# Sigmoid attention begun after the first batch; the second batch's mixing moved into its quads

**Profiler page.** How to read it: one execution, slowest core, us unless ns; L and a number is a source line. 1 busy time by engine, 2 the same in 40 slices (tenths; PEclk the granted TensorE clock), 3 DMA queues, 4 the chain that set the end, 5 groups by cost and what they waited for, 6 DMA issues and landing times. The chain is left out here.

```text
span 651.1 us, 12171 instructions
## 1 busy us (share of the span) xinstructions
PE 583.4 (90%) x4427; PEld 350.8 (54%) x4427; DVE 434.0 (67%) x1238; ACT 447.4 (69%) x797; POOL 136.4 (21%) x366
## 2 busy tenths in 40 slices
PE   5799999999999999999988786479999999888893
PEld 4565565655565566655545785333333333367773
DVE  3677766677766776677744286645565667696986
ACT  4677878788787877878855032269999999923331
POOL 0011111110111111111112142202343453330112
PEclk9899999999999999999989998669999999998998
DMA  5000000000000000000001202000000000000000
GB/s 197 1 2 1 0 2 2 2 2 1 1 2 1 1 1 1 2 2 1 2 2 68 91 1 68 0 2 1 1 2 2 1 1 2 3 1 1 17 18 32
DMA packets 4442, 8.66 MB, mean 13 GB/s; under 512 B 896, under 2 KB 2976, under 8 KB 4128
## 3 DMA queue, kind: packets, MB, share of 16 engines
q1 hardware_dynamic: 4384, 7.90, 3.5%
HBM read 6.85 MB, written 1.05 MB: 12 GB/s over the span
## 5 line engine op out<-in xcount | busy, mean ns | idle before, releaser
L298 ACT ACTIVATE a_e<-a_e,a_min 128x1024 f32<-128x1024 f32 (+7 forms) x256 | 195.4, 765 | 37.8 <-DVE a_min L356 37.0
L356 DVE CUSTOM_DVE_ANT_0 a_e<-psum,a_masks 128x1024 f32<-128x1024 f32 (+7 forms) x256 | 179.9, 754 | 40.9 <-PE psum L209 40.9
L224 PE MATMUL psum<-a_e,a_vs 128*64 128x512 f32 (+3 forms) x768 | 142.7, 499 | 5.0 <-POOL a_vs L421 4.2
L962 ACT ACTIVATE z_t<-psum 128x1024 f32<-128x1024 f32 x144 | 135.6, 1043 | 9.2 <-PE psum L831 8.2
L421 POOL TENSOR_TENSOR a_vs<-a_v,a_rec 128x128 f32<-128x128 f32 x128 | 52.1, 407 | 299.4 <-DVE a_rec L364 209.1
L224 PEld LDWEIGHTS psum<-a_e,a_vs 128*64 128x64 f32 x768 | 47.4, 136 | 80.5 <-issue 43.0
L889 PE MATMUL psum<-z_t,m_v 128*32 128x512 f32 (+3 forms) x832 | 78.2, 476 | 1.8 <-DVE z_t L1084 1.4
L209 PE MATMUL psum<-a_qh,a_kh 64*128 64x384 f32 (+3 forms) x384 | 74.3, 382 | 4.2 <-DVE a_min L356 4.2
L209 PE MATMUL psum<-a_qh,a_kl 64*128 64x384 f32 (+3 forms) x384 | 67.0, 342 | 0.0
L209 PE MATMUL psum<-a_ql,a_kh 64*128 64x384 f32 (+3 forms) x384 | 66.8, 342 | 0.0
L672 POOL COPY m_work<-m_work 32x64 f32<-32x64 f32 x120 | 41.0, 342 | 94.7 <-DVE m_work L1103 79.4
(11 more groups left out here) (173 smaller groups left out, 823.6 us busy)
## 6 DMA issues: line engine op xcount, KB each, us to landing
z_t<-in_x_t SPq DMA_DIRECT2D x2, 512.0 KB, 4.8
m_work<-in_x_rows SPq DMA_DIRECT2D x1, 1024.0 KB, 4.7
m_choice<-in_choices SPq DMA_DIRECT2D x1, 1024.0 KB, 6.8
z_t<-in_w SPq DMA_DIRECT2D x2, 512.0 KB
out<-z_t SPq DMA_DIRECT2D x4, 256.0 KB, 2.1
z_t<-in_w_kq SPq DMA_DIRECT2D x1, 896.0 KB, 8.2
z_t<-in_w_v SPq DMA_DIRECT2D x1, 512.0 KB, 5.3
wo<-in_w_o SPq DMA_DIRECT2D x1, 512.0 KB, 8.9
```

The source lines that it names most:

```text
L224: m = pe.matmul(z_acc[h * DH0:(h + 1) * DH0, c0:c1], v_scaled[i][:, h, :], e[h][i][:, c0:c1], start=(PLACE[i] == 0), stop=True, skip_group ...
L298: nc.scalar.activation(e[h][i][:, :], e[h][i][:, :], ACT.Exp, bias=row_min[:, h, i:i + 1], scale=-1.0, accum_out=row_sum[:, h, i:i + 1]).t ...
L356: nc.vector.tensor_tensor_reduce(e[h][i][:, :], scored(s, what, i, h), masks[:, T - w:T], 1.0, LARGEST, ALU.add, ALU.min, row_min[:, h, i: ...
L962: nc.scalar.activation(a[n % RING1][:, 2 * pair:2 * pair + 2, 0:width_of(t)], slot_of(s, t, pair), ACT.Sigmoid, scale=4.0 * DH1 ** -0.5).t ...
```

**Starting point.**

| | us |
|---|---|
| median of three runs | 654.36 (652.73 to 655.0) |
| the profiled execution, its own time | 653.15 |
| its span in the trace | 651.1 |
| TensorE, busy in the span | 583.4 (90%) |
| VectorE, busy | 434.0 (67%) |
| ScalarE, busy | 447.4 (69%) |
| GpSimd, busy | 136.4 (21%) |
| ScalarE line 962, the sigmoids of the attention, 144 of them | 135.6 |

**Computes.**

```python
x = layernorm(x + L0_attn(x))                 # softmax attention, 16 heads of 64

# L0_ffn: mixing with the token before
x_prev = concatenate([zeros, x[:, :-1, :]], axis=1)
xr = mu_r * x + (1.0 - mu_r) * x_prev
xk = mu_k * x + (1.0 - mu_k) * x_prev
r = sigmoid(xr @ W_r.T)
k_act = square(relu(xk @ W_k.T))
x = layernorm(x + r * (k_act @ W_v.T))

# L1_attn: 16 heads of 8
Q, K, V = x_h * sign(bv_q), x_h * sign(bv_k), x_h * sign(bv_v)
attn = where(causal, sigmoid(Q @ K.T * 8 ** -0.5 * 4.0), 0.0)
x = layernorm(x + attn @ V)

# L1_ffn: 8 experts, one for each token, at most 256 places each
x = layernorm(x + experts(x))
```

**Change tried.** The sigmoid attention begins when groups 0 and 1 are split. Groups 2 and 3 are projected and first normalised around that point (their `apply1` runs on GpSimd). Their transposes, key, receptance and value products run inside quads 0 to 3, in the half of the accumulator that is not in use at that tile (`second_batch`); VectorE copies results out of it, does the work that ScalarE did for these groups except the receptance's sigmoid (`late_gates`), and splits them in quad 3. Their `apply2` also runs on GpSimd. The loads are reordered: the first batch's rows and the small tensors come first, the choices and the second batch's rows last. In the work before the attention, group 1 no longer alternates with group 3. `norm_root` loses its last four steps, for all normalisations. In the experts, the first `hidden` is issued one tile earlier, a few steps are shifted by one, and `apply4` of the third group runs at step 4 of the last group instead of step 7. `split_experts` moves from quad 2 to quad 4.

```diff
 def norm_root(nc, pool, norm, g, minus_half):
...
-    nc.gpsimd.tensor_tensor(inverse[:, :], shifted[:, :], minus_half, ALU.pow).then_inc(done, 1)
-    pool.wait_ge(done, before + 2)
-    nc.gpsimd.tensor_tensor(square[:, :], inverse[:, :], inverse[:, :], ALU.mult).then_inc(done, 1)
...
-    nc.gpsimd.tensor_tensor(inverse[:, :], inverse[:, :], square[:, :], ALU.mult).then_inc(norm["inverse_ready"], 1)
+    nc.gpsimd.tensor_tensor(inverse[:, :], shifted[:, :], minus_half, ALU.pow).then_inc(norm["inverse_ready"], 1)
...
-            sp.dma_start(x1[:, :, :], x_rows).then_inc(x_loaded, 16)
+            sp.dma_start(x1[:, 0:NB, :], x_rows[:, 0:NB, :]).then_inc(x_loaded[0], 16)
             sp.dma_start(cols[:, 0:4], columns).then_inc(small_loaded, 16)
-            sp.dma_start(choice[:, :, :, :, :], choices).then_inc(small_loaded, 16)
...
+            sp.dma_start(choice[:, :, :, :, :], choices).then_inc(choice_loaded, 16)
+            sp.dma_start(x1[:, NB:, :], x_rows[:, NB:, :]).then_inc(x_loaded[1], 16)
...
             norm_root(nc, pool, norm1, 2, minus_half)
+            norm_apply(pool, nc.gpsimd, norm1, 2, y1[0], x1[:, rows(2), :], x1_ready)
...
+                if s in (0, 1):
+                    norm_root(nc, pool, norm2, s + 2, minus_half)
+                    norm_apply(pool, nc.gpsimd, norm2, s + 2, y2[s], x2[:, rows(s + 2), :], x2_ready)
...
             pe.wait_ge(w_o_loaded, 16)
+            project(0, 0, 4)
+            project(1, 0, 3)
+            pe.wait_ge(small_loaded, 16 * 4)
+            transpose1(0, bank_b[0])
+            project(1, 3, 4)
+            project(2, 0, 1)
+            key(0, bank_a[0])
+            receptance(0, bank_b[0])
+            project(2, 1, 2)
+            value(0, bank_a[0])
+            transpose1(1, bank_b[1])
+            project(2, 2, 4)
+            key(1, bank_a[1])
+            receptance(1, bank_b[1])
+            pe.wait_ge(gate_ready, 1)
+            transpose2(0, bank_b[0])
+            value(1, bank_a[1])
+            project(3, 0, 1)
+            transpose1(2, bank_b[2])
+            project(3, 1, 3)
+            pe.wait_ge(gate_ready, 2)
+            transpose2(1, bank_b[1])
...
+                if tile_number(s, t) == 0:
+                    pe.wait_ge(y1_ready, GROUPS)
...
+            def second_batch(s, t):
+
+                low, high = acc[:, 0:HALF], acc[:, HALF:]
+                if (s, t) == (0, 2):
+                    key(2, high)
+                if (s, t) == (0, 3):
+                    pe.wait_ge(relu_ready, 3)
+                    receptance(2, high)
+                if (s, t) == (0, 7):
+                    pe.wait_ge(stack_ready, chunk_number(1, ("k", 0)) + 1)
+                    transpose1(3, low)
...
+                if (s, t) == (2, 2):
+                    value(3, high)
+                if (s, t) == (3, 2):
+                    transpose2(2, high)
+                if (s, t) == (3, 3):
+                    pe.wait_ge(x2t_read, 1)
+                    transpose2(3, high)
...
             def weigh(s, t):
...
+                if t == HIGH_HALF_FIRST and s == 0:
+                    pe.wait_ge(receptance_read, 1)
+                if t == HIGH_HALF_FIRST and s == 1:
+                    pe.wait_ge(relu_ready, 4)
+                if t == HIGH_HALF_FIRST and s == 2:
+                    pe.wait_ge(gated_ready, 4)
+                if t == HIGH_HALF_FIRST and s == 3:
+                    pe.wait_ge(x2t_read, 2)
...
-            pe.wait_ge(split_ready, GROUPS)
-            for chunk in CHUNKS:
-                stack(0, chunk)
+            stack(0, ("q", 0))
+            stack(0, ("k", 0))
+            project(3, 3, 4)
+            stack(0, ("q", 1))
+            stack(0, ("k", 1))
...
-            for t in range(NT - BEHIND, NT):
-                weigh(QUADS - 1, t)
+            weigh(QUADS - 1, NT - 2)
+            last_part["hidden"](pe, 0)
+            weigh(QUADS - 1, NT - 1)
...
             split_high(0)
             transposed1(2)
-            relu_and_gates(2)
             split_high(1)
-            transposed1(3)
-            relu_and_gates(3)
-            split_high(2)
-            split_high(3)
...
+                    if (s, t) == (0, 5):
+                        late_gates(2)
+                    if (s, t) == (1, 5):
+                        late_gates(3)
...
             for s in range(QUADS):
...
                 mask(s, 1)
+                if s == 0:
+                    statistics1(3)
+                    late_relu(2, high)
+                if s == 1:
+                    read_receptance(3, high)
+                if s == 2:
+                    gate_values(3, high)
+                if s == 3:
+                    read_turned(2, high)
...
                 mask(s, 2)
+                if s == 0:
+                    read_receptance(2, high)
+                if s == 1:
+                    late_relu(3, high)
+                if s == 3:
+                    read_turned(3, high)
+                    late_split(2)
...
                 mask(s, 3)
+                if s == 3:
+                    late_split(3)
                 turn(s, 0)
+                if s in (0, 1):
+                    late_square(s + 2)
                 if s == 2:
-                    split_experts()
+                    residual2(3)
...
                     stacked(s + 1, ("k", 0))
+                if s == 0:
+                    late_transposed1(3, low)
+                if s == 1:
+                    gate_values(2, low)
                 if s == 4:
+                    split_experts()
                     statistics3(0)
...
                 mask(s, 8)
+                if s == 0:
+                    late_prev(3)
+                    mix(3)
+                if s == 1:
+                    residual2(2)
...
-            if x == 7 and g >= 1:
+            if x == 4 and g >= 1:
                 apply4(g - 1)
```

More of the change, by code:

```diff
@@ L548, in in_work @@
             return work[:, starts[0]:starts[0] + width]
+        y1 = [blocks(in_work()) for _ in range(2)]
         x1 = in_work(B * T).rearrange("p (n d) -> p n d", d=P)
@@ L577, in mix_and_sigmoid_attention @@
         last_part = last_part_in(spare, ctx)
-        x_loaded = sem("x_loaded")
+        x_loaded = [sem(f"x_loaded{b}") for b in range(B)]
+        choice_loaded = sem("choice_loaded")
         small_loaded = sem("small_loaded")
@@ L586, in mix_and_sigmoid_attention @@
         mixed_in = sem("mixed_in")
-        rk_psum = sem("rk_psum")
+        k_psum = sem("k_psum")
+        r_psum = sem("r_psum")
+        receptance_read = sem("receptance_read")
         gate_ready = sem("gate_ready")
@@ L596, in mix_and_sigmoid_attention @@
         x2t_psum = sem("x2t_psum")
+        x2t_read = sem("x2t_read")
         x2t_high = sem("x2t_high")
@@ L734, in _, with project @@
         def _(pe):
-            def project(g, half):
-                for j in range(half * GB // 2, (half + 1) * GB // 2):
+            def project(g, first, last):
+                for j in range(first, last):
                     n = g * GB + j
@@ L743, in project, with transpose1 @@
                                       start=(pair == 0), stop=(pair == PAIRS - 1))
-                if half == 1:
+                if last == GB:
                     m.then_inc(out_ready, 1)
-            def transpose1(g):
+            def transpose1(g, bank):
                 pe.wait_ge(x1_ready, g + 1)
                 for j in range(GB):
-                    m = pe.transpose(bank_b[g][:, j * P:(j + 1) * P], x1[:, g * GB + j, :], ident)
+                    m = pe.transpose(bank[:, j * P:(j + 1) * P], x1[:, g * GB + j, :], ident)
@@ L751, in transpose1, with key, receptance @@
                 m.then_inc(x1t_psum, 1)
-            def receptance_and_key(g):
+            def key(g, bank):
+                pe.wait_ge(mixed_in, 2 * g + 1)
+                pe.matmul(bank, w3[:, 1, :], mixed[1][g % 2], start=True, stop=True).then_inc(k_psum, 1)
+            def receptance(g, bank):
                 pe.wait_ge(mixed_in, 2 * g + 2)
-                pe.matmul(bank_a[g], w3[:, 1, :], mixed[1][g % 2], start=True, stop=True).then_inc(rk_psum, 1)
                 for j in range(GB):
-                    m = pe.matmul(bank_b[g][:, j * P:(j + 1) * P], mixed[0][g % 2][:, j * P:(j + 1) * P], w3[:, 0, :],
+                    m = pe.matmul(bank[:, j * P:(j + 1) * P], mixed[0][g % 2][:, j * P:(j + 1) * P], w3[:, 0, :],
@@ L812, in stack @@
                 b, hq, c = s // (QUADS // B), s % (QUADS // B), "qk".index(what)
+                pe.wait_ge(split_ready, b * GROUPS // B + half + 1 if s else 2)
+                if s == 0 and chunk == ("q", 1):
+                    pe.wait_ge(x1t_ready, 3)
+                if s == 1 and chunk == ("q", 1):
+                    pe.wait_ge(x1t_ready, 4)
+                if s == 2 and chunk == ("q", 1):
+                    pe.wait_ge(gated_ready, 3)
                 at = slice(b * T + half * HALF, b * T + half * HALF + HALF)
@@ L835, in scores @@
```

(125 more changed lines are left out.)

112 lines of the change are left out of this document (31 added, 81 removed).

**After the run.** New time over old: 0.9644, so faster.

| | before | after |
|---|---|---|
| median of four runs, us | 654.68 (652.73 to 656.52) | 630.76 (627.93 to 635.98) |
| ratio to before | | 0.9644 (95% interval 0.9574 to 0.9714) |
| the profiled execution, span, us | 651.1 | 626.1 |

The kernel became 23.9 us faster. The head of the page after: busy us of each engine, and the granted TensorE clock in 40 slices of the span.

The account below looks back on a forecast made before the run. Latency was taken to bound the kernel where the change acts, with ScalarE setting the pace behind it. The terms, -26 in front, +6 in the quads and -2 in the tail, gave -22 us: 632 us, between 625 and 643.

Parts of the forecast that it names:

- What bounds the stage: From 364 to 429 us latency bounds, no engine full; behind it ScalarE sets the pace, busy 16.93 of 17.40 us a quad.
- The gain in front: Ahead of the first sigmoid: 18.6 us plus 7 us more, 26 us gained in all.
- The first term: First sigmoid needs the first batch alone, split by 406.10 us, not the second's at 424.73 us: 18.6 us gained.
- The second term: The first batch's own chain shortens through loads, shorter roots and group 3's steps leaving group 1's: 7 us gained.
- the earlier loads: At setup, which waited 10.54 us for loads: these now stand ahead of the choices, some 3 us gained.
- The shorter root: Each root loses four steps, 1.07 us; three or four such roots lie on the first batch's chain.
- taking the second batch's steps out from between those of the first: On the first batch's chain: group 3 no longer runs between group 1's steps; no size of its own given.
- The loss in the quads: In the sigmoid attention's quads, extra work on ScalarE, TensorE and VectorE gives back 6 us.
- TensorE's and VectorE's extra work: In quads 0 to 3: TensorE some 7 us; VectorE about 7 us in quad 0, less in the next three.
- The two gates on ScalarE: In the quads: ScalarE gets two gates, costing about 1.2 us.
- The tail: At the end: third group's normalising, 1.11 us, leaves and the last root loses 1.07 us; 2 us gained.
- The way to the other side: TensorE, waiting in order for VectorE and GpSimd, starves ScalarE 8 us in each of quads 0 to 3: 658 us.

**Why the prediction was right.**

The prediction was 632 us, between 625 and 643, and the kernel took 630.76 us. The main cause is the one it named: the sigmoid attention begins when the first batch is ready, so the second batch's chain of dependent short steps leaves the path, and its work fits into the attention at some third of what it cost outside. With the loads, the shorter root and the tail changed as in the new kernel but the attention still begun after all four groups, the time was 643.88 us against 654.85 us; the first sigmoid then came 67.77 us after the first projection, and 45.79 us in the changed kernel. The early start is thus worth 21.98 us in front and costs 7.8 us in the quads, some 14 us net; the other parts are worth 7.86 us in front and 1.58 us in the tail, together some two fifths of the whole (11.0 of 24.1 us in the medians).

- **What bounds the stage.** The step was that latency, not an engine, bounds the mixing, and ScalarE the quads. For the stretch that left the path this is borne out: in the 18.63 us between the two batches' last splits the busiest engine, VectorE, worked for 10.71 us. It is less true of the first batch's chain: between 384 and 400 us TensorE was busy for 14.99 of 16 us. And ScalarE no longer sets the pace in quad 1 of the new kernel, where it is busy for 17.64 of 20.79 us and TensorE for 19.18 us. TensorE's busy time in the whole span fell by 8.9 us with the same number of products, 7.3 us of it from the first projection to the last sigmoid, where the mean granted clock rose from 0.82 and 0.99 (ahead of the first sigmoid and behind it) to 0.96 and 1.00. The prediction had not seen the clock.
- **The gain in front, forecast 26 us, measured 29.84 us.** The first term, 18.6 us from the end of the first batch's split to that of the second, is what went: 18.63 us. The second term, 7 us for the first batch's own chain, was too small: 11.1 us. In it the earlier loads gave 3.64 us (forecast some 3). The shorter root was put at three or four times 1.07 us; with the long root put back into the changed kernel the chain from setup to split grew by 4.21 us. That leaves 7.46 - 4.21 = 3.25 us for taking the second batch's steps out from between those of the first, for which the prediction had left next to nothing. This is the term that was mis-sized, and the order of counting matters: with all four groups interleaved and the short root, the same stretch took 40.26 us, with the second batch's steps out 34.20 us, so 6.06 us for the steps against 1.40 us for the root and the loads. Steps, new order and clock (a mean of 0.92 and 0.95 in the two stretches) were not told apart.
- **The loss in the quads, forecast 6 us, measured 7.83 us.** TensorE's and VectorE's extra work were both named, and both count. With three quarters of the columns of TensorE's extra products left out the stage was 4.28 us shorter, with seven eighths of the columns of most of VectorE's extra work left out 2.10 us, with both 6.73 us. So TensorE's extra work is the larger part: it had 1.39 us of idle time in a quad and got products of 1.1 us each, three of them in quad 1 (group 2's first transpose and mixing stayed ahead of the attention, so three of the second batch's four transposes moved, as the prediction counts). That idle time is no safe price, though: quad 2 got one product of 1.16 us and grew by 1.46 us, of which 0.67 us went with three quarters of that product. The two gates on ScalarE, forecast at 1.2 us, hold it for 0.52 us each; with both cuts the quad with the first of them took 17.36 us, no more than a quad before, so they are not shown to cost anything. What was misjudged is the place: the prediction saw VectorE most loaded in quad 0, which lost 1.13 us; quad 1 lost 3.39 us. The mixing of group 3 is issued at the end of quad 0, and its 2.1 us run in quad 1, ahead of the cast and a mask with which that quad begins; two products follow at once. Some 0.4 us of the loss lies in quad 5, with none of the second batch's work in it.
- **The tail, forecast 2 us, measured 1.70 us** (82.15 to 80.45 us). The wait for the last root fell from 2.59 to 1.47 us and the third group's normalising left the path. With the loads, root and tail changed alone the tail took 80.57 us, so the early start has no part in it.
- **The way to the other side**, TensorE starving ScalarE by 8 us in each of four quads and 658 us, did not come near: the worst quad lost 3.39 us. TensorE did wait for VectorE, but 0.3 to 1.0 us at a time.

Gain and loss were both put too low, by 3.8 and 1.8 us, so the total came out closer than its terms; that is luck. Some 1.3 us of the 25.0 us between the two traces lie ahead of the first projection, where the same instructions ran; over eight traces that point moved by 2.1 us.

**What to carry to other kernels.**

Where a stage is bound by the latency of a chain and the next by one engine, ask of each part of the first what the second really needs to begin; here half the input was enough, and 18.6 us of chain came back as some 8 us of extra work. In pricing the move, look at the engine next to the limit (here TensorE, with 1.39 us of idle time a quad) and not only at the one at the limit; its idle time is the least part of the price, as one product of 1.16 us in a quad went with 1.46 us. Look also at the order at the boundary between two rounds: the quad whose cast and mask stood behind 2.1 us of other work, and which also got the most extra products, lost 3.39 us, the others 1.13 to 1.50 us. What a shorter step is worth depends on what fills the wait for it: four steps less in each of four roots, 1.07 us each, went with 4.21 us where the first batch's chain ran nearly alone, and, with the loads reordered too, with 1.40 us where the second batch's work was interleaved with it. And read one round at a time: quads that were left alone repeated within 0.02 us, so effects of half a microsecond could be placed from single traces.

**What the runs showed of the hardware.**

The stretch of the mixing with long waits ran mostly at TensorE's lower clock, and the same products did not once they lay among the attention's. From 400 to 430 us, the kernel before, and the value product in it; then the changed kernel in the same 30 us, and a value product in quad 1:

```profile
400.00:430.00 30.00, 15.25 (x54) 10.63 (x54) 18.25 (x56) 5.52 (x9) 7.63 (x23) 0.60 0.09 34
...
406.46 1.91 PE L766 MATMUL psum<-m_w,m_work 128*128 128x128 f32 x8
```

```profile
400.00:430.00 30.00, 26.76 (x269) 11.28 (x270) 20.86 (x37) 26.34 (x30) 10.59 (x23) 1.00 0.09 33
...
434.16 1.16 PE L763 MATMUL psum<-m_w,m_work 128*128 128x128 f32 x8
```

Before, TensorE was busy for 15.25 of 30 us and was granted 0.60 of its clock, a mixture of 1.2 and 2.4 GHz; after, busy for 26.76 us, it had the full 2.4 GHz. The value product took 1.91 us and 1.16 us. How much of the 18.6 us was the clock's was not tried. An estimate from the trace before: the six groups of products that began in that stretch took 8.96 us, and groups of the same lines between 391 and 399 us, at the full clock, 5.39 us; so at most some 3.6 us, and the waits are the larger part. The Trainium skill says in "TensorE: Matmul & The Clock Gate", in the section on what is actually happening, that an idle array falls to 1.2 GHz and a busy one is given 2.4 GHz, and that the point of change varies from run to run of one kernel. The trace agrees with the first; the two runs of the kernel with a quarter of the late products agree with the second: in the first tiles of the attention the granted clock was 0.50 in one and 1.00 in the other, and quad 0 was 2.10 us longer. An effect of that size in one trace is not evidence until the clock of the stretch has been read.

GpSimd normalised a group of four tiles in 3.22 us at the beginning of the attention and in 4.75 us in quad 2, where VectorE needs 1.11 us. It lay off the path in both places; what slowed the second was not tried.
